# Image chain inside the second block's attention, both middle feed-forwards as single interleaved blocks, expert weights copied and held

## The diff under test

The chain from context to image and keys is taken out of the last stage. Its products, quantisations and maxima are placed at fixed steps of the 32 pairs of l2x, the keys go to a tensor in device memory, and the last stage loads them; in that stage only the text product is left ahead of its attention. The maxima of the context are made in the 16-head attention. The first feed-forward becomes one block: normalising, transposes and the router's products stand between the first experts' work, and the gates are needed from the third expert on. The ternary rounding of the last two weights (f1, f2) moves from the first feed-forward to GpSimd in l2f, and all mean magnitudes are made in the first stage. l2f becomes one block with its layer norm, and chooses experts for two halves of the tokens. In the routed tiles ScalarE and VectorE copy a tile's up weights to fixed buffers, and TensorE holds them in the array and streams the rows, so that the hidden values come out transposed; the transposes and the copy ahead of them go, and the buffers of rows, hidden values and outputs are doubled.

The core of the diff (order of TensorE in the first feed-forward, GpSimd there, the image chain, l2f, the routed tiles, the last stage):

```diff
...
+                turn_rows(0)
+                turn_rows(1)
+                hidden(0)
+                turn_rows(2)
+                hidden(1)
+                outputs(0)
+                turn_rows(3)
+                hidden(2)
+                outputs(1)
+                route(0)
+                route(1)
+                hidden(3)
+                outputs(2)
+                route(2)
+                route(3)
+                hidden(4)
+                outputs(3)
+                turn_logits()
+                for n in range(4, N):
+                    if n + 1 < N:
+                        hidden(n + 1)
+                    outputs(n)
...
+                done = 0
+                for e in range(2, E):
                     split(e)
-                    if e:
-                        for n in range((e - 1) * ternary.steps() // (E - 1), e * ternary.steps() // (E - 1)):
-                            ternary.step(pool, n)
...
+class Vision:
+
+
+    TURN, SPREAD, FIRST = (0, 11, 22), (1, 12, 23), (2, 13, 24)
+    UNITS = ((4, 4, 5, 6, 7, 8, 8, 9), (15, 16, 16, 17, 18, 19, 20, 20), (26, 27, 28, 28, 29, 30, 31, 32))
+    LOADED = 16 * 5
...
+                    elif kind == "w":
+                        g, j = m
+                        c, half = divmod(j, 2)
+                        pe.wait_ge(view.loaded, view.LOADED)
+                        pe.wait_ge(view.quantised, NC * g + c + 1)
+                        for k in range(KD):
+                            rows = HALF_C if g == 0 and k else P
+                            last = pe.matmul(t[:], view.weight(g, half, k, rows), view.q[0:rows, k, c * CH:(c + 1) * CH], start=k == 0, stop=k == KD - 1)
...
+                        if g == 0:
+                            act.activation(view.x[:, half, w], place[u][:], ACT.Identity, bias=view.bias[:, half:half + 1],
+                                           scale=view.scale[:, 0:1]).then_inc(unit_read, 1)
+                        elif g == 1:
+                            for b in range(2):
+                                last = act.activation(view.x[:, half, c * CH + b * S:c * CH + (b + 1) * S], place[u][:, b * S:(b + 1) * S], ACT.Identity,
+                                                      bias=view.bias[:, 2 + half:3 + half], scale=view.scale[:, 1:2], accum_out=K.avg[:, half, 2 * c + b:2 * c + b + 1])
+                            last.then_inc(unit_read, 1)
+                        else:
+                            if c:
+                                act.wait_ge(view.stored[half], 16 * c)
+                            act.activation(view.staged[half][:], place[u][:], ACT.Identity, bias=view.bias[:, 4 + half:5 + half],
+                                           scale=view.scale[:, 2 + half:3 + half]).then_inc(unit_read, 1)
...
+                        c = n - view.FIRST[g] - 1
+                        if 0 <= c < NC:
+                            dve.wait_ge(view.lifted, NC * g + c + 1)
+                            if g:
+                                dve.wait_ge(unit_done, number["w", (g - 1, 2 * c + 1)] + 1)
+                            dve.tensor_scalar(view.q[:, :, c * CH:(c + 1) * CH], view.lift[:, c % 2, :, :], ROUND, None, ALU.subtract).then_inc(view.quantised, 1)
+                        for j in range(2 * NC):
+                            if g < 2 and view.UNITS[g][j] == n - 1:
+                                c, half = divmod(j, 2)
+                                dve.wait_ge(unit_read, number["w", (g, j)] + 1)
+                                dve.tensor_reduce(view.part[:, g, j:j + 1], view.x[:, half, c * CH:(c + 1) * CH], AX, ALU.max,
+                                                  apply_absolute_value=True).then_inc(view.part_ok, 1)
...
+                                source = CT if g == 0 else view.x
+                                pool.tensor_scalar(view.lift[:, c % 2, :, :], source[:, :, c * CH:(c + 1) * CH], view.inv[:, g:g + 1], ROUND,
+                                                   ALU.mult, ALU.add).then_inc(view.lifted, 1)
...
-    cross_attention(K, "l2x", K.first < 4, ctx_max=K.ctx_max)
+    cross_attention(K, "l2x", K.first < 4, vision=Vision if K.last >= 6 else None)
...
+            @block.gpsimd
+            def _(pool):
+                for i in range(FRONT_TERNARY, len(TERNARY)):
+                    pool.wait_ge(ternary.loaded[i], 16)
+                for n in range(ternary.steps()):
+                    ternary.step(pool, n)
...
+                turn_rows(0)
+                turn_rows(1)
+                pe.wait_ge(loaded, LOADED)
+                first_products(0)
+                turn_rows(2)
+                first_products(1)
+                turn_rows(3)
+                first_products(2)
+                first_products(3)
+                turn_hidden(0)
+                for c in range(NC):
+                    outputs(c, 0)
+                    if c + 1 < NC:
+                        turn_hidden(c + 1)
+                    outputs(c, 1)
...
+                normalise(0)
+                normalise(1)
+                normalise(2)
+                dve.wait_ge(loaded, LOADED)
+                add_bias(0)
+                normalise(3)
+                add_bias(1)
+                choose(0)
+                add_bias(2)
+                weigh(0)
+                add_bias(3)
+                choose(1)
+                weigh(1)
+                for c in range(NC):
+                    add_outputs(c)
...
                 def up(i):
-                    e = expert(pe, i)
                     pe.wait_ge(xT_ok, i + 1)
+                    pe.wait_ge(w_act, i + 1)
+                    pe.wait_ge(w_dve, i + 1)
                     for half in range(2):
-                        for k in range(KD):
-                            last = pe.matmul(up_b[half][:], xT[:, k, :], wu[:, ds(e * KD + k, 1), half * CH:(half + 1) * CH].rearrange("p a n -> p (a n)"),
-                                             start=k == 0, stop=k == KD - 1)
+                        if i >= 2:
+                            pe.wait_ge(hT_act if half == 0 else hT_dve, i - 1)
+                        for j in range(HT // 2):
+                            m = half * (HT // 2) + j
+                            for k in range(KD):
+                                last = pe.matmul(up_b[i % 2][half][:, j * P:(j + 1) * P],
+                                                 chosen[i % 2][:, k, m * P:(m + 1) * P], xT[i % 2][:, k, :],
+                                                 start=k == 0, stop=k == KD - 1)
                         last.then_inc(up_done, 1)
 
                 def down(i):
                     e = expert(pe, i)
                     pe.wait_ge(hT_act, i + 1)
                     pe.wait_ge(hT_dve, i + 1)
+                    if i >= 2:
+                        pe.wait_ge(y_biased, i - 1)
                     for m in range(HT):
-                        last = pe.matmul(y_b[:, 0:D], hT[:, m, :], wd[:, ds(e * HT + m, 1), :].rearrange("p a n -> p (a n)"),
+                        last = pe.matmul(y_b[i % 2][:, 0:D], hT[i % 2][:, m, :], wd[:, ds(e * HT + m, 1), :].rearrange("p a n -> p (a n)"),
                                          start=m == 0, stop=m == HT - 1)
                     last.then_inc(y_done, 1)
-
-                def turn_hidden(i):
-                    for half in range(2):
-                        pe.wait_ge(h_act if half == 0 else h_dve, i + 1)
-                        for j in range(HT // 2):
-                            m = half * (HT // 2) + j
-                            last = pe.transpose(turn_b[half][:, j * P:(j + 1) * P], h[:, m * P:(m + 1) * P], K.ident[:])
-                        last.then_inc(turned, 1)
...
+                def choose(i):
+                    e = expert(act, i)
+                    if i >= 2:
+                        act.wait_ge(up_done, 2 * (i - 1))
+                    act.activation(chosen[i % 2][:, 0, :], wu[:, ds(e * KD, 1), :].rearrange("p a n -> p (a n)"), ACT.Copy).then_inc(w_act, 1)
...
+                    for m in range(HT // 2):
+                        last_one = act.activation(hT[i % 2][:, m, :], up_b[i % 2][0][:, m * P:(m + 1) * P], ACT.Relu, bias=b1[:, ds(e * HT + m, 1)])
+                    last_one.then_inc(hT_act, 1)
...
+                def choose(i):
+                    e = expert(dve, i)
+                    if i >= 2:
+                        dve.wait_ge(up_done, 2 * (i - 1))
+                    dve.tensor_copy(chosen[i % 2][:, 1, :], wu[:, ds(e * KD + 1, 1), :].rearrange("p a n -> p (a n)")).then_inc(w_dve, 1)
...
-        global_quant(K, "l3q0", [([(CT[:, 0, :], qa[:, 0, :]), (CT[0:HALF_C, 1, :], qa[0:HALF_C, 1, :])], s[:, 0:1]),
-                                 ([(XT[:, k, :], qa[:, 2 + k, :]) for k in range(KD)], s[:, 1:2])],
-                     maxima=[K.ctx_max[:].rearrange("p b k -> p (b k)"), text_max[:]])
-        VIS, FUSED = CT, XT
```

(167 more changed lines are left out.)

726 lines of the change are left out of this document (371 added, 355 removed).

## What the kernel has to compute

```python
# L0 feed-forward: 2 shared and 16 routed experts of width 128, top 4
probs = softmax(xt @ router_w.T)
topk_p, topk_i = top_k(probs, TOP_K)
act = gelu(up_r) * gate[:, :, None]
# L2 attention: 8 heads of 64
sim = einsum('bihd,bjhd->bhij', q, k) * SCALE
out = einsum('bhij,bjhd->bihd', softmax(sim), v).reshape(B, Nq, H * DIM_HEAD) @ Wo + bo
# L2 feed-forward: 8 experts of width 32, top 2
s = _ln(r, g_r, b_r) + sigmoid(alpha) * _ln(c, g_c, b_c)
delta = delta + (silu(Vf @ W1[e].T + b1[e]) @ W2[e].T + b2[e]) * we[:, None]
# L3 attention: bitnet_linear = int8 rows (one scale for the tensor) x ternary weights
vis = bitnet_linear(dinov2_features, W_d2v, b_d2v)     # the context
image_embeds = bitnet_linear(vis, W_img, b_img)
fused = bitnet_linear(text_embeddings, W_txt, b_txt)   # x
for Wa, ba in ((W_att0, b_att0), (W_att1, b_att1)):
    kv = bitnet_linear(image_embeds, Wa, ba)
    ...
avg_img = mean(image_embeds, axis=1)
# L3 feed-forward: 8 experts of width 1024, top 2
h = relu(xf @ W1[e] + b1[e]); y = h @ W2[e] + b2[e]
```

## The kernel as it stood

| | us |
|---|---|
| median of 3 runs | 1756.88 (1754.15 to 1757.24) |
| the profiled execution's own time | 1757.79 |
| span of the profile | 1756.0 |
| PE busy | 1458.9 (83%) |
| PE weight loads busy | 1085.2 (62%) |
| DVE busy | 998.6 (57%) |
| ACT busy | 798.9 (45%) |
| POOL busy | 581.9 (33%) |

### One profiled run, no edit

The page is one execution under the profiler, slowest core; times in us unless marked ns, Lnnn a source line. Parts: engine busy times, 40 slices in busy tenths (PEclk is TensorE's granted clock), DMA queues, the critical chain, the costliest instruction groups (busy, mean ns, idle before and its releaser), DMA issues. The chain is left out here.

```text
span 1756.0 us, 28182 instructions
## 1 busy us (share of the span) xinstructions
PE 1458.9 (83%) x8616; PEld 1085.2 (62%) x8630; DVE 998.6 (57%) x2448; ACT 798.9 (45%) x1905; POOL 581.9 (33%) x784
## 2 busy tenths in 40 slices
PE   4669999599999999586999968744757559999997
PEld 3458888577777777354777745521534436666765
DVE  3668888855555555487566646355765423333332
ACT  2444444465555555286655533244647213233231
POOL 0068887454434333301545300000102522222222
PEclk9869999799999999898999999866987669999999
DMA  7000004149100000100000000050002721111110
GB/s 267 1 25 24 24 24 155 40 139 284 46 1 1 1 1 1 37 1 4 1 1 1 1 24 1 1 195 0 1 1 97 265 75 50 48 48 47 51 43 7
DMA packets 63737, 89.34 MB, mean 51 GB/s; under 512 B 7024, under 2 KB 55040, under 8 KB 62720
## 3 DMA queue, kind: packets, MB, share of 16 engines
q1 hardware_dynamic: 58336, 75.08, 13.9%
q0 software_dynamic: 5280, 12.74, 2.2%
HBM read 56.09 MB, written 33.54 MB: 51 GB/s over the span
## 5 line engine op out<-in xcount | busy, mean ns | idle before, releaser
L1264 POOL TENSOR_SCALAR XT<-XT,l1x_rs 128x256 f32<-128x256 f32 x256 | 118.4, 483 | 189.3 <-DVE l1x_rs L1176 189.3
L1121 ACT ACTIVATE XT<-bank,l1x_nmax 128x256 f32<-128x256 f32 x256 | 118.7, 471 | 68.6 <-DVE l1x_nmax L1180 68.6
L1180 DVE TENSOR_REDUCE l1x_nmax<-bank 128x2 f32<-128x512 f32 x128 | 87.5, 685 | 109.6 <-PE bank L1028 109.6
L2342 PE MATMUL bank<-l3x_wu,XT 128*128 x312 | 142.6, 600 | 0.8 <-issue 0.8
L2351 PE MATMUL bank<-l3x_wd,CT 128*128 x624 | 141.5, 380 | 1.8 <-DVE CT L2419 1.8
L1040 PE MATMUL bank<-ident,XT 128*128 128x128 f32 x768 | 120.6, 279 | 8.9 <-POOL XT L1264 3.3
L2351 PEld LDWEIGHTS bank<-l3x_wd,CT 128*128 128x128 f32 x624 | 115.6, 190 | 17.1 <-issue 2.9
L837 DVE SCALAR_TENSOR_TENSOR X<-bank,l0f_gates,X 128x256 f32<-128x256 f32 x288 | 118.8, 473 | 0.0
L1040 PEld LDWEIGHTS bank<-ident,XT 128*128 128x128 f32 x768 | 84.0, 140 | 42.7 <-POOL XT L1264 24.0
L2386 ACT ACTIVATE CT<-bank,l3x_b 128x128 f32<-128x128 f32 x156 | 44.5, 368 | 139.7 <-PE bank L2360 139.7
L1187 DVE COPY l1x_pt<-bank 128x512 f32<-128x512 f32 x128 | 87.9, 687 | 29.7 <-PE bank L1040 29.7
(11 more groups left out here) (518 smaller groups left out, 3902.6 us busy)
## 6 DMA issues: line engine op xcount, KB each, us to landing
slots<-blank SPq DMA_DIRECT2D x9, 1987.5 KB, 22.8
l3x_wu<-in_L_ffn_W SPq DMA_DIRECT2D x8, 1024.0 KB
l3x_wd<-in_L_ffn_W SPq DMA_DIRECT2D x8, 1024.0 KB
XT<-slots SPq DMA_DIRECT2D x39, 132.5 KB, 2.1
l0e_wu<-in_L_ffn_upT SPq DMA_DIRECT2D x18, 128.0 KB, 2.1
l0e_wd<-in_L_ffn_downT SPq DMA_DIRECT2D x18, 128.0 KB, 2.3
X<-in_x SPq DMA_DIRECT2D x1, 2048.0 KB, 8.7
tern_back<-in_L_xattn_W_f1T SPq DMA_DIRECT2D x1, 2048.0 KB, 10.4
```

The lines of the kernel that those rows point to most:

```text
L1121: act.activation(pr[n % 3][:, i, q, :], sc[(2 * n + i) % 3][:, q * S:(q + 1) * S], ACT.Exp, bias=nmax[:, n % 3, i, q:q + 1], accum_out=sum ...
L1180: dve.tensor_reduce(nmax[:, n % 3, i, :], sc[(2 * n + i) % 3][:].rearrange("p (q s) -> p q s", q=QT), AX, ALU.max, negate=True).then_inc(m ...
L1264: pool.tensor_scalar(t, t, rs[:, n % 3, i, q:q + 1], 1.0, ALU.mult, ALU.mult).then_inc(norm_ok, 1)
L2342: last = pe.matmul(up_b[half][:], xT[:, k, :], wu[:, ds(e * KD + k, 1), half * CH:(half + 1) * CH].rearrange("p a n -> p (a n)"), start=k ...
```

## Timing with the edit

The edit saved 2.7% of the run time.

The changed kernel takes 1707.76 us, the median of 4 runs (1704.4 to 1712.53). The kernel before took 1756.68 us beside it, so the ratio is 0.9726, with a 95% interval from 0.9695 to 0.9758: 49 us less, where 82 us less was forecast. The profiled execution took 1712.53 us with a span of 1710.8 us, 45.2 us less than the span before.

What follows compares the result with a forecast made beforehand. Dependencies bind the image chain, first router and second feed-forward; TensorE paces the 8-head attention and routed tiles. Sum 45 - 14 + 17 + 20 - 4 + 18 = 82 us off, so 1675 us, range 1635 to 1715.

Steps and rivals of the forecast that it cites:

- The chain: Image chain, last stage to 8-head attention: 45 of 65 us go; attention pays 14, about 10 of it matmuls.
- The second feed-forward (l2f): Layer norm block and two of four choices run beside products, GpSimd's rounding slows VectorE meanwhile: minus 20 us.
- The routed tiles: Eight transposes go (0.87 us), up product takes 3.84 us: a tile 0.46 us shorter, 39 tiles 18 us.
- The first feed-forward: Router's 35 us laid under the experts, still taking some TensorE and VectorE time there: minus 17 us.
- The first stage: Sums of f1 and f2 make this stage some 4 us longer.
- The way to the other side: Unhidden weight loads pace up product at 0.19 us, attention pays 30, feed-forwards gain only 20: near 1790 us; slower 0.06.

## Looking back

### Why the kernel became faster, and why by 49 us and not by 82

The main cause of the gain is the move of the image chain, from context to keys, out of the last stage into the 8-head attention. The last stage up to the routed tiles became 41.1 us shorter (266.7 to 225.6), the attention 18.0 longer. With the chain alone put back, the kernel took 1730.62 us instead of 1707.76: the move is worth 22.9 us of the 49. The first feed-forward gave 11.1 us and the routed tiles 11.9.

**The chain: right in kind, nearly right in size.** The forecast took 45 us off the last stage, as that stretch had TensorE busy for only 27 of its 65 us and waited on maximum after maximum; 41.1 came. About 4 us were lost as SyncE issues seven loads at the start of that stage: VectorE's first op on the text, the part that stayed there, came after 7.47 us of idling instead of 3.86; this is read from the traces and was not tried. In the attention 14 us were forecast to be paid, 18.0 were: the moved products took 13.6 us of TensorE, not 10, and 4.4 us were waits. TensorE was busy for 195 of the attention's 216 us, so what was laid into it had to be paid in full.

**The second feed-forward (l2f): this step failed.** The forecast took 20 us off it, since it was "bound by dependencies"; 1.9 came. TensorE was busy for 83.1 of its 110.8 us, so only 27.7 us were there to be had, and 20 asked for most of them. And the forecast had named what went wrong, GpSimd's rounding of two weights that moved into this stage, without giving it a price. With the rounding replaced by one filling pass at a time when VectorE has nothing to do, the stage took 99.1 us instead of 108.9. So the new order of the stage is worth 11.7 us (110.8 - 99.1), and in these traces the rounding took 9.8 of them back. It did so in two ways. VectorE's small ops, 0.17 and 0.29 us long, became 1.19 and 1.17 beside a rounding pass; they stand ahead of a root and a copy on ScalarE that TensorE waits for, and its longest wait for them was 6.24 us instead of 3.58. And TensorE's granted clock was near its lower level after waits (0.54 and 0.52 in two stretches of 6.5 and 10.1 us), so that the same 336 records kept TensorE busy for 88.1 us instead of 82.7. The second way is not the same in every run: with the image chain put back in the last stage and the rounding untouched, l2f took 104.0 us, with one such stretch instead of two and TensorE busy for 85.4 us. So the rounding costs between 4.9 us (104.0 - 99.1) and 9.8 us of this stage, as far as the traces show.

The Trainium skill, "SBUF — State Buffer", section "Who interferes with whom", says that VectorE and GpSimd share one pair of ports, which is locked for a whole instruction, and that VectorE's tensor_scalar in its two-port form, and ops with two inputs in SBUF beside a GpSimd op that reads SBUF, contend for it while tensor_reduce never does. The trace agrees for two of the three: beside a rounding pass the tensor_reduce took 0.29 us, as it did without the rounding, and the tensor_scalar behind it 1.19 us instead of 0.17. For ops with two inputs it is mixed: beside one and the same pass a tensor_tensor took 1.17 us and the next one 0.29, which is the length of both without the rounding.

**The routed tiles: right in the products, wrong on what bounds them.** The forecast took the tile's period to be TensorE's work and made that 0.46 us shorter, 18 us in all. TensorE's work fell by even more, from 7.98 to about 7.25 us, as the new up product ran at 0.112 us a record where 0.12 had been taken. But each tile waits for the write of the tile ahead of it before it reads the output rows it adds to, and the loop of write, issue, read, add and issue took about 7.6 us; it had been just short enough to hide behind 7.98. VectorE's wait for these reads grew from 25.1 to 144.0 us in all. The loop became the bound and only 11.9 us came. With the reads made from the input instead, so that none waits for a write, the period was 7.24 us, the tiles' stretch 299.2 us instead of 318.2, and the kernel took 1692.52 us: the loop costs 15 us of this kernel by the medians and 19 by its stage.

The Trainium skill, "DMA: Bandwidth & Descriptors", section "Anatomy of one DMA — SWDGE (gpsimd) path", gives each DMA a fixed cost of about 2.0 us besides the time for its bytes. The trace agrees so far: it has 2.47 us for a write of 128 rows of 256 values and 2.99 us for a read, both above that cost. By the page's figure, as an estimate, 4.0 of the loop's 7.6 us would not get shorter with smaller tiles; no run here tried another size.

**The first feed-forward: right in kind, too large.** Laying the router under the experts was forecast to give 17 us, and 11.1 came. TensorE waited 10.5 us, 6.1 at once, for the split of the hidden values, which stood behind the choice of experts in VectorE's program. That is read from the trace, not tried.

**Smaller terms.** The first stage, which now sums two more weights, became 0.7 us longer, not 4. The 16-head attention became 2.7 us longer, which was not forecast; the maxima of the context are made there now, but no run took them out. The way to the other side, a weight load that paces the up product at 0.19 us a record, did not come true: records followed each other at 0.112 us with a weight load of 0.194 us each.

The misses add up: 18 us in the second feed-forward, 6 in the routed tiles, 6 in the first feed-forward, 4 in the last stage, 4 in the attention, 3 in the 16-head attention, less 3 in the first stage and 1 elsewhere, 37 between the forecast 82 and the 45 by which the spans differ. Nearly all of them go one way, so that the time came out 33 us above the 1675 forecast and within 8 us of the end of its range, 1715; no large errors cancelled.

### What to carry to other kernels

Before a stage "bound by dependencies" is given a gain, subtract the busy time of its fullest engine from its length: that difference is all there is to take as long as that engine's work stays the same, and work that moves into the stage on another engine must be priced by what it does to short ops on the path. When the pace of a loop is brought down, add up the next chain that runs from one turn to the next (here write, read and add through device memory, 7.6 us against 7.98) and stop the gain there. Moving a chain of short steps under a stage with a full TensorE gains the stretch that the chain took, less all of its products and some waits (here 41.1 us less 18.0).

### What was unexpected of the hardware

- One filling pass of GpSimd, 5.22 us on 128x6144 bf16 values, held a VectorE tensor_scalar on 128x16 numbers for 4.74 us, though the pass reads nothing.
- In the second feed-forward TensorE's granted clock was near half behind waits of 2.79 us (0.52 for 10.1 us) and, without the rounding, of 1.63 us (0.56 for 7.8 us). With the chain put back in the last stage the same place had a wait of 1.20 us and no such stretch; the products of 256 columns there took 1.13 us in groups of four, against 2.07 at the low clock. What decides it is not shown.
- Matmuls of 128 float columns with a new weight load each, 194 ns of load a record, followed each other every 112 ns.
